# Single semaphore increments inserted into TensorE's unrolled steps, so that a step has 1024 instructions

**Profiler page.** One profiled execution on the slowest core, in us unless ns is written; L12 is line 12 of the kernel. 1 busy time (PEld: TensorE's weight loads), 2 busy tenths in 40 slices (PEclk: granted clock), 3 DMA queues, 4 the chain that ended last, 5 costly groups with the idle time before them and its releaser, 6 DMA issues.

```text
span 3346.3 us, 128353 instructions
## 1 busy us (share of the span) xinstructions
PE 3189.6 (95%) x51488; PEld 2280.0 (68%) x51488; DVE 2888.9 (86%) x5656; ACT 2792.8 (83%) x5313; POOL 2681.3 (80%) x1798
## 2 busy tenths in 40 slices
PE   8999799999999999999999999999999999999996
PEld 5777466776666666666666767777776776666665
DVE  6999788988888888888888889999999998888884
ACT  5776588888888888887888899988999998888884
POOL 1000498999989889988988999999999998898992
PEclk9999999999999999999999999999999999999998
DMA  2000011111211111211111211112211112111112
GB/s 68 0 0 0 1 39 35 35 37 47 59 38 36 40 40 49 51 40 33 34 40 49 51 40 40 40 36 56 49 40 40 40 40 55 44 40 29 38 40 53
DMA packets 127300, 128.92 MB, mean 39 GB/s; under 512 B 62380, under 2 KB 75824, under 8 KB 126832
## 3 DMA queue, kind: packets, MB, share of 16 engines
q1 hardware_dynamic: 123232, 112.38, 13.8%
q10 hardware_dynamic: 3600, 9.50, 0.9%
HBM read 19.04 MB, written 2.10 MB: 6 GB/s over the span
## 4 chain that ended last, share of the span: by engine, by line
PE 88%; issue 4%; DVE 3%; POOL 2%; ACT 1%; DMA 1%; SPq 1%; ACTq 0%; POOLq 0%; DVEq 0%
PE ps L1319 27%; PE ps L1341 11%; PE ps L1334 9%; PE ps L1350 9%; PE ps L1363 8%; PE ps L1311 8%; PE ps L1373 4%; PE ps L1175 3%; PE ps L1167 2%; PE ps L1164 2%; PE ps L1187 1%; PE ps L1160 1%; PE ps L1200 1%; POOL area L452 1%; PE ps L1295 1%
## 5 line engine op out<-in xcount | busy, mean ns | idle before, releaser
L1319 PE MATMUL ps<-Wqkv,xsT 128*128 128x512 f32 x2304 | 1108.0, 603 | 9.0 <-DMA Wqkv<-ffn_Wqkv 3.3
L452 POOL TENSOR_TENSOR area<-area,tab 128x512 f32<-128x512 f32 x768 | 958.3, 1276 | 38.3 <-ACT area L640 37.7
L1319 PEld LDWEIGHTS ps<-Wqkv,xsT 128*128 128x128 f32 x2304 | 392.7, 191 | 312.4 <-issue 201.2
L474 POOL TENSOR_TENSOR area<-area,lsum 128x1024 f32<-128x1024 f32 x192 | 365.4, 1903 | 281.5 <-DVE lsum L938 280.0
L640 ACT ACTIVATE area<-ps 128x512 f32<-128x512 f32 x768 | 455.1, 593 | 33.7 <-PE ps L1319 33.0
L459 POOL TENSOR_TENSOR area<-area 128x1024 f32<-128x1024 f32 x192 | 451.4, 2373 | 5.9 <-DVE area L997 5.5
L459 POOL TENSOR_TENSOR AQb<-AQb,area 128x1024 f32<-128x1024 f32 x192 | 449.8, 2365 | 0.1
L645 ACT ACTIVATE area<-area 128x1024 f32<-128x1024 f32 x384 | 396.5, 1065 | 0.1
L1341 PE MATMUL ps<-Wo,area 128*128 128x128 f32 x3072 | 377.0, 281 | 10.5 <-issue 10.4
L1363 PE MATMUL ps<-kT,area 64*32 64x64 f32 x24576 | 315.1, 225 | 59.8 <-issue 59.2
L1341 PEld LDWEIGHTS ps<-Wo,area 128*128 128x128 f32 x3072 | 357.4, 195 | 20.6 <-issue 11.9
(11 more groups left out here) (124 smaller groups left out, 6559.6 us busy)
## 6 DMA issues: line engine op xcount, KB each, us to landing
BD<-area SPq DMA_DIRECT2D x1440, 64.0 KB, 2.0
Wqkv<-ffn_Wqkv ACTq DMA_DIRECT2D x12, 512.0 KB, 4.4
x2s<-x2s SPq DMA_DIRECT2D x96, 56.0 KB, 2.1
Wo<-ffn_Wo SPq DMA_DIRECT2D x6, 512.0 KB, 5.1
Wqkv<-ffn_Wqkv ACTq DMA_DIRECT2D x12, 256.0 KB, 3.1
W<-ffn_W SPq DMA_DIRECT2D x6, 341.0 KB
x2s<-x2s SPq DMA_DIRECT2D x96, 7.5 KB, 2.1
x2s<-x2s SPq DMA_DIRECT2D x96, 0.2 KB, 1.7
```

The source lines that it names most:

```text
L452: pool.tensor_tensor(b4[:, :, here], q4[:, :, there], s4[:, :, here], ALU.mult).then_inc((s_bq, s_bk)[j], 1)
L474: pool.tensor_tensor(p3, p3, lsum[:, 1, :].unsqueeze(2).broadcast_to([P, HEADS, 2 * WIN]), ALU.mult).then_inc(s_pn, 1)
L1319: mm(home(kind + part), xsT[:, par, t * P:(t + 1) * P], Wqkv[:, w0:w0 + 512], start=True, stop=True).then_inc(done, 1)
```

**Starting point.**

| | before |
|---|---|
| median of 3 | 3352.76 us |
| the profiled execution | 3348.17 us, span 3346.3 us |
| TensorE matmuls (PE) | 3189.6 us busy, 95% of the span |
| TensorE weight loads (PEld) | 2280.0 us, 68% |
| VectorE (DVE) | 2888.9 us, 86% |
| ScalarE (ACT) | 2792.8 us, 83% |
| GpSimd (POOL) | 2681.3 us, 80% |
| chain that ended last | PE 88%, issue 4%, DVE 3%, POOL 2% |
| DMA queue that loads instructions for the kernel's long program | q8 instruction: 390 packets, 6.39 MB |

**Task.**

```python
def attn_layer(x, Wqkv, qs, ksc, Wo):
    b, n, _ = x.shape
    qkv = x @ Wqkv
    q, k, v = jnp.split(qkv, 3, -1)
    sh = lambda t: t.reshape(b, n, HEADS, DIM_HEAD).transpose(0, 2, 1, 3)
    q, k, v = (sh(q), sh(k), sh(v))
    q = l2norm(q) * qs
    k = l2norm(k) * ksc
...
    q = q * cos * scale + rotate_half(q) * sin * scale
    inv = 1.0 / scale
    k = k * cos * inv + rotate_half(k) * sin * inv
    out = local_attention(q, k, v)
    out = out.transpose(0, 2, 1, 3).reshape(b, n, INNER)
    return out @ Wo
...
for i in range(DEPTH):
    x = attn_layer(shift_tokens(x), Wqkv[i], q_scale[i], k_scale[i], Wo[i]) + x
    x = ffn_layer(shift_tokens(x), ln_g[i], ln_b[i], W1[i], b1[i], W2[i], b2[i]) + x
return x
...
x = x + _L0_attn_ref(_layernorm(x, axis=-1), L0_attn_Wq, L0_attn_Wk, L0_attn_Wv, L0_attn_Wo)
x = x + _L0_ffn_ref(_layernorm(x, axis=-1), L0_ffn_Wqkv, L0_ffn_q_scale, L0_ffn_k_scale, L0_ffn_Wo, L0_ffn_ln_g, L0_ffn_ln_b, L0_ffn_W1, L0_ffn_b1, L0_ffn_W2, L0_ffn_b2)
```

**Modification.** A helper `fill` issues single increments of a semaphore that nothing waits for. 50 of them stand ahead of the first step of the stack. Each full step gets three more, one behind each of the projections Q01, K00 and V11; the one behind V11 is left out in three steps of every layer, which makes 45 in 16 steps. The other engines' programs are as before.

```diff
+def fill(eng, counted, count):
+
+    for _ in range(count):
+        eng.sem_inc(counted, 1)
...
                 begin = isinstance(n, int) and n == 0
                 loaded = 16 * (layer + 1)
                 if begin:
+                    fill(pe, i_fill, 50)
                     pe.wait_ge(a_oe, SEQS)
                 if now:
                     turn_x(n)
...
                 if now:
                     project(n, "Q", "01", par)
+                    fill(pe, i_fill, 1)
                     if begin:
                         a_output(SEQS - 1)
                     if first:
                         pe.wait_ge(d_wk, loaded)
                     need(pe, s_x, SEQS + n - 3)
                     project(n, "K", "00", par)
+                    fill(pe, i_fill, 1)
                 if one:
                     need(pe, s_te, nth(n - 1, EVICTED, "q00"))
                     project(n - 1, "V", "11", old)
+                    fill(pe, i_fill, 0 if (n - 1) % SEQS in (0, 1, 3) else 1)
                 if now:
                     need(pe, s_hq, nth(n, PARTS["Q"], "00"))
                     project(n, "K", "01", par)
```

More of the change, by code:

```diff
@@ L146, in build @@
                  "s_o s_oe s_ve s_wo s_r1 d_sh s_lnc s_lnr s_lnn s_ln s_xn s_xne s_h s_gl s_g s_y s_xc "
-                 "s_tab s_ct s_nq s_nk s_n0 s_half d_wv1 d_bd0 d_bd1")
+                 "s_tab s_ct s_nq s_nk s_n0 s_half d_wv1 d_bd0 d_bd1 i_fill")
         S = {n: sem(n) for n in names.split()}
@@ L154, in build @@
          s_o, s_oe, s_ve, s_wo, s_r1, d_sh, s_lnc, s_lnr, s_lnn, s_ln, s_xn, s_xne, s_h, s_gl, s_g, s_y, s_xc,
-         s_tab, s_ct, s_nq, s_nk, s_n0, s_half, d_wv1, d_bd0, d_bd1) = [S[n] for n in names.split()]
+         s_tab, s_ct, s_nq, s_nk, s_n0, s_half, d_wv1, d_bd0, d_bd1, i_fill) = [S[n] for n in names.split()]
         cosp = ps[:, 2, 0:SEQ].rearrange("p (t j d) -> p t j d", t=TILES, j=2)
```

**After the run.** Change in run time: -2.7%.

The kernel after takes 3264.32 us (median of 4, 3263.94 to 3268.1) against 3354.43 us before (median of 4), a ratio of 0.9733 with a 95% interval of 0.9717 to 0.975: 90 us less. The profiled execution of the kernel before was itself 6 us faster than this median, so the two profiles lie 84 us apart.

What follows compares the result with a forecast made beforehand. TensorE was taken to bound the stack. From 3353 us, 95 x 1.14 = 108 us came off, less some 17 us for first steps and layer starts, giving 3262 us, range 3242 to 3305 us.

Steps and rivals of the forecast that it cites:

- Where the interruption stops: In the first scores: the 50 increments and the step's own three hold the pause 63 instructions ahead of their end.
- Its period of 256 instructions: On TensorE: the pause was read as a fetch every 256 instructions, from places in steps 3 and 86.
- Exposed behind short instructions, hidden elsewhere: In the stack: the pause hurts where short instructions have emptied the queue, 1.80 us in step 86, and is hidden elsewhere.
- One recurring pause, in the scores: TensorE's one recurring idle time is a pause inside the scores, 47 times for 59.2 us, waiting for nothing shown.
- All steps as fast as the clean ones: All steps take about 29.12 us, as steps 78 to 79, against a mean of 30.26 us: 108 us less.
- The increments cost nearly nothing: The added increments stand behind long projections or ahead of a wait, so they cost nearly nothing.
- The sum: Over 95 steps, 108 us less, minus some 17 us for first steps and layer starts, giving 3262 us.
- The other side: Place off by some 20 instructions or more, pause exposed in all steps: 30.92 us each, 3415 us; chance of slower 0.07.

**Why the prediction was right, and which of its steps missed.**

**The main cause** of the 90 us: in the kernel before, TensorE's stream of instructions was interrupted every 256 instructions to wait for the next block of them, and since a step had 1021 instructions on average, the interruption moved by 2.8 instructions per step through all parts of the step; 47 times it fell where it stopped the scores, for 59.2 us. With steps of 1024 instructions and 50 more ahead it stands still, 62 instructions before the end of the first scores, where it is mostly hidden: 6 times and 9.0 us remain. With the same steps of 1024 but no increments ahead it stood 5 matmuls, about 10 instructions, before that end and showed 69 times for 101.2 us, and the kernel took 3382.58 us, 1.4% more than the kernel before beside it; with 128 more ahead it stood in the second scores, 95 times for 66.3 us, and the kernel took 3378.62 us, 1.3% more. So it is the place that counts, and the filled steps only hold it. That the interruption is the loading of instructions is shown by the instruction queue: all 195 pauses of over 0.45 us in five traces end 1.16 to 1.59 us behind the end of one of its packets.

- **Where the interruption stops.** The prediction worked out 63 instructions ahead of the end of the first scores, from two places in the trace before, 83 steps apart, and the missing 2.8 per step. The trace after shows 31 matmuls of two instructions left, 62. Right within a matmul.
- **Its period of 256 instructions.** It was read from the same two places, and held: with 256 further increments ahead the steps took 29.39 us against 29.35 us, and the place and the number of pauses stayed. The Trainium skill, page "Runtime: NRT & Kernel Launch", section "Instruction fetch mechanics", says that the instruction memory is refilled in blocks of 16 KiB, which are 256 instructions. The 391 packets of 6.41 MB in the instruction queue, 16.4 KB each, agree with it, and so does their number: with 0 and 50 increments in the program there were 390 packets, with 270 and 320 there were 391, with 448 and 576 there were 392. The same section calls the cost of a block's boundary mostly hidden; here that depends on the place, from nothing to 2.4 us in the kernel before.
- **Exposed behind short instructions, hidden elsewhere.** This held as far as it was tested. All 195 pauses end 2.1 to 3.5 us behind the start of their packet, so a pause shows where TensorE runs out of instructions sooner than that: behind the first scores' short ones, whose 256 take some 1.5 us, it cost 0.9 to 2.1 us in the kernel with no increments ahead and those in the steps kept. The prediction took the place among the instructions alone to decide. In that kernel the same place showed the pause in some steps and not in others, by when the packet started.
- **One recurring pause, in the scores.** The prediction named only the 59.2 us there. The output, the feed-forward's first matmuls and the value sums had another 19.6 us of it. This did no harm to the sum, which was taken from whole steps.
- **All steps as fast as the clean ones.** The prediction took the clean 29.12 us of steps 78 to 79 for all 95 steps, 108 us less, and took off 17 us for the starts of the kernel and of the layers. Measured: 29.35 us, 86.8 us less over the 95 steps, so 21 us below the 108. The first two steps of the five later layers took 13 us more than clean ones, and 8.3 us of these are the pauses that still show, one in the second step of each, behind the wait for the weights. The first three steps of the stack cost nothing (85.8 us, less than three clean ones), against the prediction, and some 10 us are spread over the other steps. The prediction had allowed for the layer starts only in one lump and had not seen that the pause shows there: in these five steps the packet starts 0.2 to 0.3 us behind the start of the scores, in the others some 7 us ahead of it or 1.7 to 2.0 us behind it.
- **The increments cost nearly nothing.** This step failed for the 50 ahead: the first step starts 5.9 us later (376.2 against 370.3 us), with 7.0 us of waiting ahead of it, and runs with 178 and 306 in place of 50 give 0.15 us for each. It was wrong that they would hide behind the wait for the attention's end. For those inside the steps it held: the changed kernel has steps of 29.10 us (from 812.42 to 841.52 us), like the clean ones of 29.12 us before, with three increments in each.
- **The sum, and luck in it.** In the profiles, 95 steps gave 86.8 us, the end 2.9 us, the 50 increments took 5.9 us: 83.8 us in the span, with some 17 of the 86.8 us as less busy time of the matmuls, which the difference of whole steps had in it without my naming it. The forecast of 91 us less met the 90 us measured, partly because a gain of 2.9 us at the end that it had not counted stood against the 5.9 us, and partly because the profiled execution of the kernel before was 6 us faster than its median. To meet it within 1 us was luck: in the later runs the kernel before took 3336.02 us, 18 us less. The kernel with 306 ahead took 3308.97 us beside it, which less its 39.3 us of further increments is 3270 us. So the change was worth some 66 us there, by this estimate.
- **The other side.** The forecast's way to slower was a place off by some 20 instructions, at 3415 us. The kernel with no increments ahead, but with those in the steps, is that case, off by 50: it was slower than before, though by 47 us and not by 62, since the pause did not show in each step and cost 1.5 us and not 1.8 us where it did.

**What to carry to other kernels.**

Where an engine is busy nearly always and its program is written out, look for idle time that waits for nothing in the profile, and note how many instructions are left behind it in successive steps: if that number moves evenly, the period and the drift can be worked out, and with them the place at which a padded step would hold it. Padding the step to a multiple of the period is only half of it: with the wrong number ahead the padded kernel was 1.4% slower than the unpadded one. Put the padding behind long instructions, where it was free here; ahead of the first step each increment cost 0.15 us. Then look at the packets of the instruction queue in a window around the pause: they tell whether it is the loading of instructions, and why it shows in one step and not in the next.

**What the runs showed of the hardware that was not expected.**

- A semaphore increment that nothing waits for held TensorE's stream for 0.153 to 0.154 us, by the differences of the waits with 50, 178 and 306 of them (7.0, 26.6, 46.3 us). Three in a step behind projections of 0.86 us added nothing.
- A pause of 1.72 us was followed by a lower clock: the output behind it took 5.39 us at a mean granted clock of 0.70, with a stretch of 2 us at 0.50 (1.2 GHz) in it, against 3.77 us at 1.00 one step later, behind a pause of 1.60 us. Why the one and not the other is open. After 46.3 us of increments without a matmul, in the kernel with 306 of them, the clock stood at half, as its windows show (columns as above):

```profile
380.00:400.00 20.00, 0.00 (x0) 0.00 (x0) 0.00 (x0) 0.00 (x0) 0.00 (x0) 0.50 0.00 0
400.00:420.00 20.00, 3.20 (x5) 1.46 (x6) 0.00 (x0) 1.22 (x3) 0.00 (x0) 0.50 0.00 1
```

- A packet of the instruction queue, 16384 bytes, took 0.9 to 2.1 us, and a pause that followed it ended another 1.16 to 1.59 us behind its end, in all 195 pauses of over 0.45 us between matmuls of the stack, in five traces.
- The same place with the same instructions around it showed the pause in some steps and not in others (69 pauses in 95 steps with no increments ahead), and with 50 ahead only in the five steps behind a wait for weights. What told them apart is when the packet started: during the first scores, the pause showed; 1 us and more ahead of them or some 2 us behind their start, it did not. What moves the start of the packet is open.
